# Three lists of adds instead of one, and a row of maxima stored by three DMAs, in a Flamingo stack

## The chip, the cores and the metric

The kernel runs on one core of a Trainium2 chip. The metric is the device time of one execution in microseconds (us), the median of several. All times below are of the kernel before the change. TensorE is called PE, VectorE DVE, ScalarE ACT, GpSimd POOL and SyncE SP. SP computes nothing: it issues DMAs, as POOL does for gathers.

## The reference, cut to what matters

A stack of four layers works on `x` (32 sequences of 128 tokens, 128 features) with a context `ctx` (32 x 128 x 256). Each layer adds a cross attention and a feed-forward part, both gated by a tanh:

```python
x = x + tanh(g_xattn[0]) * L0_xattn(ctx, layernorm(x))      # 16 heads
x = x + tanh(g_ffn[0])   * L0_ffn(layernorm(x))             # ternary weights, 128 -> 512
x = x + tanh(g_xattn[1]) * L1_xattn(layernorm(x), ctx)      # 16 heads
x = x + tanh(g_ffn[1])   * L1_ffn(layernorm(x))             # causal attention, 8 experts, top 2
x = x + tanh(g_xattn[2]) * L2_xattn(ctx, layernorm(x))      # 8 heads
x = x + tanh(g_ffn[2])   * L2_ffn(layernorm(x))             # 8 experts, top 2, gelu
x = x + tanh(g_xattn[3]) * L3_xattn(layernorm(x), ctx)      # norm, linear, rows of the context
x = x + tanh(g_ffn[3])   * L3_ffn(layernorm(x))             # quantised gate, up and down
```

Two pieces matter for the change. In each attention a softmax needs the largest score of every query row and head. And the second mixture of experts (L2_ffn) gives every token the sum of two experts' rows, each times its gate: `x[b] += w0 * y[row0] + w1 * y[row1]`.

## The kernel before, in words

**Planning.** `make_plan()` (L504) writes one list of steps, and each engine's program replays those steps in which it has a part, in that order. Every engine works its own list strictly in order, and a step that waits for a semaphore holds up all that stands behind it on that engine. The order is chosen by a list of side jobs and a clock per engine that is advanced by `reckon()` (L98), a table of durations in ns by kind of step. `chain()` (L582) makes each item of a list a side job as soon as the one before it has been planned; a job is taken when its `need` (tokens with an expected time) is due by the planner's clock, and a function that returns False is tried again some 600 ns later on that clock. `add()` (L599) puts items on a lane, a list that runs as one chain. The need of a chain's first item is read when the chain starts (L597).

**Row maxima of attention.** Scores of a sequence b are reduced on DVE (`max_parts`), and `max_rows` (planned by `m_turn`, L766) turns them with PE, copies them with ACT into `mT` (three parts of a number in bf16, 3 x H rows of 128 tokens) and has SP put them into rows 96 to 98 of the query tile Q8 (sync_program, L2870 to L2875). Row 96 + c holds part c of all H heads. PE's second pass over the scores, the one with 99 rows (Q has 96 + 3), can start only when this DMA has landed. The planner counts 650 ns of SP for it. SP also issues all the loads of the context parts (`K<-sc_k`, `Q<-sc_q`, `vraw<-in_ctx`) on the same queue.

```python
        dst = m.place(m.Q8, A.at(s.b // 2), H)[96:99, :].rearrange("c (h t) -> c h t", h=H)[:, :, o:o + 128]
        sp.wait_ge(s.use.drained, s.rows)
        load(f"m{s.k}", dst, m.mT[0:3 * H, s.k, :])
```

**Second mixture of experts and layer 3.** The sorted tokens are computed in blocks of 256 (PE: `block_up` Q,K and `block_down` WB; ACT: gelu; DVE: eviction L2346; SP: load of the block's tokens, store of its rows) in two halves h0 and h1 of 16 sequences. When all blocks of a half are stored, `fetch2(b)` has POOL gather the two rows of each of the tokens of b (two gathers of 128 rows, `DMA_INDIRECT`, L2739, into the buffer gy1k), and `add2(b)` plans `combine` (DVE, L2351, two instructions): X += gate * row, twice. The 16 combines of h0 lie beside the blocks of h1; those of h1 come at the very end, after all blocks.

Layer 3 works on groups g of four sequences, `own(g)`: x0 plans the norm statistics of X (DVE L2111, L2114), POOL makes the reciprocal root from them (L2754 to L2783, 9 instructions), ACT normalises (L2512), PE multiplies, DVE adds to U and X (`x3_add`, L2422 and L2423), a second norm follows, then the quantised feed-forward part: `quant_in` (DVE L2434 and seven small ones), `quant_int` (ACT L2651, L2653), `q_up` with Silu (ACT L2666, DVE L2453 and L2455), `q_scales` (DVE L2460 to L2464, five small ones), `h_quant` (DVE L2468), `q_down` (DVE L2473) and the store. `context(g)` makes, from the context, the rows that `x3_add` adds (`picks`, DVE L2408 and L2409; `up_scale`, DVE L2413, which PE's `psb<-VS,cst` waits for; `pick_rows`, L2417); all eight contexts lie beside the blocks of h1.

`half(h)` (L1691) starts the fetches of half h as one chain, puts own(g) of its four groups on lanes (two for h0, four for h1), where x0 is held back until sequence 4g + 3 has been added, and puts the 16 combines, b after b, on one chain of their own.

Of the kernel before, what the change touches and what calls it, by code (L numbers as in the profile page):

```python
# [97 lines left out]
def reckon(s):  # L98

    k = s.kind  # L100
    A = s.get("A")
    f = {
        "norm_in": lambda: (("dve", 450 * s.n), ("pool", {None: 2000 if s.rms else 1600, "second": 3200, "both": 4100}[s.twice])),
        "norm_out": lambda: ((s.by, (380 if s.by == "dve" else 290) * s.norm.n),),
        "transpose_x": lambda: (("pe", 220), ("act", 400)),
        "split": lambda: (("pool", 2250),) if s.which == 0 else (("dve", 1600),),
        "parts_store": lambda: (("sp", 1500 * len(s.dests)),),
        "rows_load": lambda: (("sp", 1100 if A.dh == 16 else 600),),
        "k_load": lambda: (("sp", 450),),
        "v_load": lambda: (("sp", 450),),  # L110
        "v_copy": lambda: (("dve", 330),),
        "scores": lambda: (("pe", 230 + (220 if A.bias_i is not None or A.causal else 0)), ("dve", 720)),
        "max_parts": lambda: (("dve", 1050),),
        "max_rows": lambda: (("pe", 130), ("act", 290), ("sp", 650)),
        "weights": lambda: (("pe", 230 + (220 if A.causal else 0)), ("act", 640 if A.bias_i is None else 720)),
        "sums": lambda: (("pe", 560 * len(s.blocks)),),
        "sums_copy": lambda: (("act", 620 if A.H == 16 else 400),),
# [69 lines left out]
class Plan:  # L187
# [70 lines left out]
    def dma(self, name, n=1):  # L258
        self.count[name] = self.count.get(name, 0) + 16 * n
        c = (name, self.count[name])  # L260
        self.at[c] = self.end + self.landing(name)
        self.fresh.append(c)
        self.made.append(c)
        return c

    def use(self, bank, by, fills=True):

        n = self.turn.get(bank, 0)
        self.turn[bank] = n + 1
        before = (f"free{bank}", n) if n else None  # L270
        full = self.inc("pe", f"full{bank}") if fills else None
        self.bank_free[bank] = self.inc(by, f"free{bank}")
        self.at[self.bank_free[bank]] = max(self.clock.values()) + 5000
        return Step(bank=bank, before=before, full=full, drained=self.bank_free[bank], by=by)
# [229 lines left out]
def make_plan():  # L504
    P = Plan()
    do, inc, dma, use, now = P.do, P.inc, P.dma, P.use, P.now
# [9 lines left out]
    def soon(fn, need=(), rank=2, tag=None, unit=None):  # L516

        at_ = next((i for i, x in enumerate(side) if x.rank > rank), len(side))
        side.insert(at_, Step(fn=fn, need=need, rank=rank, tag=tag, unit=(unit or fn).__qualname__))

    def run(x):
        side.remove(x)
        n = len(P.steps)
        x.fn()
        if len(P.steps) > n and "lambda" not in x.unit:
            starts[x.unit] = reckon(P.steps[n])[0][0]
# [13 lines left out]
    def later():  # L540

        c = ("later", len(P.at))
        P.at[c] = P.clock["pe"] + 600
        return c
# [31 lines left out]
    def misc():  # L576
        return soonest(range(8 - misc_turn[1], 8))
# [4 lines left out]
    def chain(fns, rank=2, tag=None):  # L582


        def part(i):
            return fns[i] if isinstance(fns[i], tuple) else (fns[i], None)

        def go(i):
            P.made = []
            if part(i)[0]() is False:  # L590
                soon(lambda: go(i), later(), rank, tag)
            elif i + 1 < len(fns):
                fn, need = part(i + 1)
                soon(lambda: go(i + 1), tuple(P.made) if need is None else need, rank, tag, fn)
            else:
                fns.append(None)
        soon(lambda: go(0), part(0)[1] or (), rank, tag, part(0)[0])  # L597

    def add(line, fns, rank=2):  # L599

        if not line or line[-1] is None:
            line[:] = fns
            chain(line, rank)
        else:
            line.extend(fns)
# [14 lines left out]
    mT_free = [None] * 4  # L620
# [126 lines left out]
    def attention(A, prep, finish, may=lambda p, what: True, hold={}):  # L747
        H, n_s, n_st, lag = A.H, A.n_s, A.n_st, A.lag
        prepped, ready_m, wait_pv, got, coming = {}, {}, [], {}, {}
# [16 lines left out]
        def m_turn(b, t):  # L766
            p, k = b // 2, b % 4
            u = use(misc(), "act")
            do("max_rows", A=A, b=b, k=k, need=t, use=u, free=mT_free[k], rows=prepped[p]["qk"], const=t_const)
            mcb_free[k] = u.full  # L770
            mT_free[k] = ready_m[b] = dma(f"dma_m{k}")

        def st_unit(b, i):
            p, b2 = divmod(b, 2)
# [580 lines left out]
    def combine(E, b, t):  # L1355
        d = inc("dve", "x")
        k = gy_at(E.i, b)
        do("combine", i=E.i, b=b, k=k, need=(t, x_done[b]), done=d)
        x_done[b] = u_done[b] = gy_free[E.i][k] = d
# [56 lines left out]
    def blocks2():  # L1416
        if "a2" not in after or "idx" not in E2.tables[1]:
            return False
        chain([*blocks(E2, 1, t_2["w"], after["a2"], misc), lambda: half(1)])
        return None  # L1420

    def end2(h):
        chain([table2] if h else [*blocks(E2, 0, t_2["w"], (after_f1, E1.done), misc), lambda: half(0), blocks2], 1 if h else 3)
# [251 lines left out]
    got2, added2 = {}, set()  # L1675

    def fetch2(b):
        k = gy_at(1, b)
        if any(gy_at(1, c) == k and c not in added2 for c in range(b)):
            return False  # L1680
        got2[b] = fetch(E2, b, after_a2)
        return None

    def add2(b):
        if b not in got2:
            return False
        combine(E2, b, got2[b])
        added2.add(b)
        return None

    def half(h):  # L1691
        if "units" not in L3:
            return False
        _, _, own, lane = L3["units"]
        if h:
            gy_free[1][8:] = [E2.done[1]] * 8
            lane(2, E2.done[1])
            lane(3, E2.done[1])
        chain([(lambda b=b: fetch2(b), ()) for b in range(16 * h, 16 * h + 16)], 1 + h)
        lanes = [[], []] if h == 0 else [[], [], [], []]  # L1700
        for g in range(4 * h, 4 * h + 4):
            first, *others = own(g)
            add(lanes[g % len(lanes)], [(lambda g=g, f=first: f() if 4 * g + 3 in added2 else False, ()), *others], 1)
        chain([(lambda b=b: add2(b), lambda b=b: got2.get(b, ())) for b in range(16 * h, 16 * h + 16)], 1)
        return None

    drain(lambda: not side)
# [1098 lines left out]
def sync_program(sp, plan, m, out):  # L2806
    io, S_ = m.io, sp.sems

    def load(name, dst, src):
        sp.e.dma_start(dst, src).then_inc(S_["dma_" + name], 16)  # L2810
# [59 lines left out]
    def max_rows(s):  # L2870
        A, H = s.A, s.A.H
        o = 128 * (s.b % 2)
        dst = m.place(m.Q8, A.at(s.b // 2), H)[96:99, :].rearrange("c (h t) -> c h t", h=H)[:, :, o:o + 128]
        sp.wait_ge(s.use.drained, s.rows)
        load(f"m{s.k}", dst, m.mT[0:3 * H, s.k, :])  # L2875

    def moe1_load(s):
        sp.wait_ge(s.need)
# [129 lines left out]
```

## Time and profile before

| what | us |
|---|---|
| median of three runs | 2088.48 |
| lowest and highest | 2086.0 and 2102.38 |
| the profiled execution | 2086.0 |
| its span, first to last instruction | 2084.2 |
| granted PE clock, mean | 0.869 of full speed |

The 1.8 us between the profiled time and the span lie before the first and after the last instruction. By the windows of the trace the stages are: attention of layer 0 from 45 to 300 us, its feed-forward part to 560, attention of layer 1 to 930, its causal attention to 1290, its experts' blocks to 1380, attention of layer 2 to 1650, blocks h0 of the second mixture to 1793, blocks h1 with the combines of h0 and own(0) to own(3) to 1952, and from there the fetches and combines of h1 and own(4) to own(7). "a to b" below is such a stretch from the span's start.

### The profile page before, as it was taken

How to read it: one execution, taken by the hardware profiler on the slowest of the kernel's cores; microseconds unless marked ns; L12 is line 12 of the kernel's file. 1: busy time of each engine (PE TensorE's matmuls, PEld its weight loads, DVE VectorE, ACT ScalarE, POOL GpSimd, SP SyncE). 2: the span in 40 equal slices, each digit the busy share in tenths (PEclk: the TensorE clock that was granted, in tenths of full speed). 3: DMA queues.
4: the chain of work that ended last, by engine and by line, in shares of the span. 5: the costliest groups of instructions: out<-in, count | busy, mean ns of one | idle time of the engine just before them, and what ended most of it. 6: DMA issues, size and time to landing. Idle time of an engine off the chain costs nothing.

```text
span 2084.2 us, 41972 instructions
## 1 busy us (share of the span) xinstructions
PE 1653.3 (79%) x14902; PEld 1176.7 (56%) x14902; DVE 1223.9 (59%) x3695; ACT 1055.3 (51%) x2173; POOL 717.8 (34%) x1202
## 2 busy tenths in 40 slices
PE   1778879999868889899998996767657687797544
PEld 0445547676646666665554675656434476686432
DVE  3657764444357777665777655355666542366666
ACT  3446643433146666554554564535343575486565
POOL 5454201200242323213455222452756530441460
PEclk9879989999978999888999999988655699898755
DMA  7647565400044645432222212254645122331100
GB/s 196 139 96 149 119 194 191 81 0 1 0 86 95 108 100 106 86 101 52 61 65 59 65 54 68 81 137 115 178 110 123 57 69 72 102 91 37 46 26 21
DMA packets 184762, 184.42 MB, mean 88 GB/s; under 512 B 24517, under 2 KB 172933, under 8 KB 178565
## 3 DMA queue, kind: packets, MB, share of 16 engines
q1 hardware_dynamic: 175548, 145.02, 30.0%
q10 hardware_dynamic: 816, 19.92, 3.0%
q0 software_dynamic: 8192, 16.79, 2.8%
q8 instruction: 122, 2.00, 0.4%
q14 instruction: 84, 0.68, 0.1%
HBM read 119.47 MB, written 80.74 MB: 96 GB/s over the span
## 4 chain that ended last, share of the span: by engine, by line
PE 28%; DMA 11%; DVE 10%; POOL 8%; issue 6%; ACT 4%; SPq 3%; DVEq 1%; ACTq 0%; POOLq 0%
PE psb L1765 19%; DMA vraw<-in_ctx 6%; PE psb L1764 4%; PE psb L1777 3%; SPq L2810 3%; POOL tok_rows L2733 3%; DVE mneg L2154 2%; DMA K<-tok_rows 1%; DMA Q<-mT 1%; DMA Q<-sc_q 1%; POOL WB L2739 1%; POOL KS L2739 1%; POOL K L2739 1%; DVE st L2111 1%; PE psb L1861 1%
## 5 line engine op out<-in xcount | busy, mean ns | idle before, releaser
L2154 DVE TENSOR_REDUCE mneg<-psb 128x4 f32<-128x512 f32 (+1 forms) x576 | 385.9, 684 | 199.8 <-PE psb L1765 196.4
L2533 ACT ACTIVATE HB<-psb 128x512 f32<-128x512 f32 x384 | 222.7, 596 | 174.7 <-PE psb L1765 172.3
L1765 PE MATMUL psb<-Q,K 99*128 99x128 bf16 (+1 forms) x1664 | 243.6, 280 | 53.0 <-DMA Q<-mT 45.3
L1765 PE MATMUL psb<-K,Q 96*128 96x128 bf16 x1280 | 182.2, 243 | 76.5 <-DMA Q<-sc_q 45.7
L1765 PEld LDWEIGHTS psb<-Q,K 99*128 99x128 bf16 (+1 forms) x1664 | 179.9, 132 | 96.9 <-issue 64.3
L2762 POOL TENSOR_SCALAR rs<-mv 128x2 f32<-128x2 f32 (+1 forms) x96 | 22.0, 229 | 574.9 <-DVE mv L2114 565.7
L2533 ACT ACTIVATE HB<-psb,bias 128x512 f32<-128x512 f32 x192 | 131.0, 683 | 124.6 <-PE psb L1765 120.5
L1765 PEld LDWEIGHTS psb<-K,Q 96*128 96x128 bf16 x1280 | 108.9, 108 | 133.7 <-issue 63.7
L1765 PE MATMUL psb<-HB,VA 128*9 128x128 f32 (+1 forms) x2560 | 145.3, 304 | 12.5 <-ACT OE L2538 12.1
L1765 PE MATMUL psb<-KS,Q 96*128 96x128 bf16 x1024 | 144.8, 231 | 10.1 <-DVE mneg L2154 10.1
L1765 PE MATMUL psb<-Q,KS 99*128 99x128 bf16 x1024 | 103.8, 225 | 2.7 <-DMA Q<-mT 2.6
L1765 PE MATMUL psb<-HB,VS 128*9 128x128 f32 (+1 forms) x2048 | 105.6, 279 | 0.3 <-ACT OE L2538 0.3
L1765 PEld LDWEIGHTS psb<-KS,Q 96*128 96x128 bf16 x1024 | 90.2, 103 | 25.2 <-DVE mneg L2154 12.9
L1765 PE MATMUL psb<-cnegb,identb 128*128 128x512 bf16 x256 | 102.5, 401 | 0.0
L1777 PE MATMUL psb<-cst,OE 128*128 128x128 f32 x480 | 90.8, 311 | 11.1 <-DVE next L2273 4.7
L1765 PEld LDWEIGHTS psb<-WB 128*128 128x128 f32 x768 | 95.8, 196 | 3.0
L1765 PE MATMUL psb<-WB 128*128 x768 | 95.3, 279 | 0.0
L2346 DVE TENSOR_TENSOR Q<-psb,HB 128x256 f32<-128x256 f32 x48 | 20.4, 425 | 124.9 <-PE psb L1765 102.1
L2733 POOL DMA_INDIRECT tok_rows<-HB,pidx x64 | 63.0, 984 | 76.9 <-DVE pidx L2276 59.1
L1765 PE MATMUL psb<-biasT,selbb 96*128 96x512 bf16 x192 | 88.7, 462 | 0.0
L1765 PEld LDWEIGHTS psb<-Q,KS 99*128 99x128 bf16 x1024 | 74.8, 101 | 22.2 <-issue 9.8
L2618 ACT ACTIVATE WB<-psb,cols 128x256 f32<-128x256 f32 x192 | 76.9, 477 | 14.2 <-PE psb L1765 12.2
(487 smaller groups left out, 3875.9 us busy)
## 6 DMA issues: line engine op xcount, KB each, us to landing
tok_rows<-in_zero ACTq DMA_DIRECT2D x16, 1152.0 KB, 32.7
K<-sc_k SPq DMA_DIRECT2D x32, 384.0 KB, 5.1
Q<-sc_q SPq DMA_DIRECT2D x32, 384.0 KB
sc_q<-comp SPq DMA_DIRECT2D x48, 192.0 KB, 3.6
K<-tok_rows SPq DMA_DIRECT2D x72, 128.0 KB, 2.1
sc_q<-comp SPq DMA_DIRECT2D x48, 128.0 KB, 3.4
vraw<-in_ctx SPq DMA_DIRECT2D x48, 128.0 KB, 6.9
KS<-sc_s SPq DMA_DIRECT2D x16, 384.0 KB
```

The source lines that it names most:

```text
L1764: return pe.e.matmul(out, w, x, start=start, stop=stop)
L1765: return pe.e.matmul(out, w, x, start=start, stop=stop, skip_group_check=True)
L1777: t = pe.e.transpose(o[:, 128 * j:128 * j + 128], src[:, 128 * j:128 * j + 128], ident)
L1861: pe.done(pe.e.transpose(PSB[s.use.bank][0:s.n, 0:128], m.otmp[:, s.k, 0:s.n], C("ident")), s.use.full)
L2111: t = v.step(e.bn_stats(m.st[:, s.k, j, :], src))
L2154: t = e.tensor_reduce(m.mneg[:, s.b % 4, s.i * A.per:(s.i + 1) * A.per], PSB[s.use.bank].rearrange("p (h k) -> p h k", h=A.per), AX.X, ALU ...
L2533: a.done(act(m.HB[:, s.slot, :], PSB[s.use.bank], ACT.Exp, bias=bz), s.use.drained)
L2618: t = act(h[:, 256 * (o + c):256 * (o + c) + 256], PSB[u.bank][:, 256 * c:256 * c + 256], ACT.Gelu, bias=m.cols[:, bass.ds(at_ + (m.col_at ...
L2733: e.indirect_dma_start(m.tok_rows, bass.IndirectOffsetOnAxis(ap=m.pidx[:, s.i, k, b:b + 1], axis=0), xf[:, 128 * s.j:128 * s.j + 128], Non ...
L2739: e.indirect_dma_start(m.gy[s.i][s.k][:, 128 * k:128 * k + 128], None, m.y_rows[s.i][s.b // 16], bass.IndirectOffsetOnAxis(ap=m.pidx[:, s. ...
L2762: then(e.tensor_scalar(r0, var, EPS, None, ALU.add))
L2810: sp.e.dma_start(dst, src).then_inc(S_["dma_" + name], 16)
```

## The change

It has three parts.

1. `reckon()` counts 1800 ns instead of 650 ns of SP for `max_rows`. No program has this number in it; it only moves the planner's clock, and so which side job is taken when.
2. The DMA of the row maxima becomes three, one for each of the rows 96, 97 and 98 of Q8, with a third of `mT` each. The semaphore is counted up by 48 instead of 16.
3. The chain of 16 combines is gone. Each group's lane now has the combines of its four sequences ahead of own(g), which is no longer held back by a test of its own.

```diff
@@ reckon
-        "max_rows": lambda: (("pe", 130), ("act", 290), ("sp", 650)),
+        "max_rows": lambda: (("pe", 130), ("act", 290), ("sp", 1800)),
@@ m_turn
-            mT_free[k] = ready_m[b] = dma(f"dma_m{k}")
+            mT_free[k] = ready_m[b] = dma(f"dma_m{k}", 3)
@@ half
-            first, *others = own(g)
-            add(lanes[g % len(lanes)], [(lambda g=g, f=first: f() if 4 * g + 3 in added2 else False, ()), *others], 1)
-        chain([(lambda b=b: add2(b), lambda b=b: got2.get(b, ())) for b in range(16 * h, 16 * h + 16)], 1)
+            add(lanes[g % len(lanes)], [*[(lambda b=b: add2(b), lambda b=b: got2.get(b, ())) for b in range(4 * g, 4 * g + 4)], *own(g)], 1)
@@ sync_program, max_rows
-        load(f"m{s.k}", dst, m.mT[0:3 * H, s.k, :])
+        for c in range(3):
+            load(f"m{s.k}", dst[c:c + 1], m.mT[c * H:c * H + H, s.k, :])
```

From L1702 on, lines of the changed kernel are 2 lower than those of the kernel before: the combine is L2351 before and L2349 after. The order moves at three places. In the attention of layers 0 and 1 only the one DMA becomes three (one pair of steps near the start of layer 0's attention changes places too).

The first place is DVE where the blocks of h1 begin. `dma_cx1` is the load of a context, `dma_gy1k` the gather of a sequence into buffer k (gy10 to gy17 for b0 to b7), K<-psb and K<-K,cst are `picks`, VS<-VS,rows is `up_scale`. Before:

```order
L2111 BN_STATS st<-xn 128x6 [waits dma_cx1]
L2111 BN_STATS st<-xn 128x6 x3
L2114 BN_AGGR mv<-st 128x2 [waits vector_step]
L2114 BN_AGGR mv<-st 128x2 x3
L2408 TENSOR_SCALAR K<-psb 128x512 [waits full3]
L2409 TENSOR_SCALAR K<-K,cst 128x512 [waits free3]
L2413 TENSOR_TENSOR VS<-VS,rows 128x512 [waits normed_act]
L2408 TENSOR_SCALAR K<-psb 128x512 [waits full0]
L2409 TENSOR_SCALAR K<-K,cst 128x512 [waits free0]
L2413 TENSOR_TENSOR VS<-VS,rows 128x512 [waits normed_act]
```

After:

```order
L2112 BN_AGGR mv<-st 128x2 x3
L2349 SCALAR_TENSOR_TENSOR X<-K,gk,X 128x128 [waits dma_gy14]
L2349 SCALAR_TENSOR_TENSOR X<-K,gk,X 128x128 [waits vector_step]
L2406 TENSOR_SCALAR K<-psb 128x512 [waits full2]
L2407 TENSOR_SCALAR K<-K,cst 128x512 [waits free2]
L2406 TENSOR_SCALAR K<-psb 128x512 [waits full4]
L2407 TENSOR_SCALAR K<-K,cst 128x512 [waits free4]
L2349 SCALAR_TENSOR_TENSOR X<-K,gk,X 128x128 [waits dma_gy10]
L2349 SCALAR_TENSOR_TENSOR X<-K,gk,X 128x128 [waits vector_step]
L2349 SCALAR_TENSOR_TENSOR X<-K,gk,X 128x128 [waits dma_gy11]
```

The combine of b4, the first item of the second lane, now stands ahead of the picks, and the combines of b0 to b3 stand between the picks and the up_scale; before, the first combine (b0) came thirteen rows behind the second up_scale. On PE, the matmul that waits for the up_scale (`psb<-VS,cst`) stands ahead of the up products of the second block of h1:

```order
L1763 MATMUL psb<-Q,K 128x256 [waits free5]
L1763 MATMUL psb<-Q,K 128x256
L1762 MATMUL psb<-VS,cst 128x512 [waits up_scaled]
L1775 MATMUL psb<-cst,K 128x128 [waits dma_xs12]
L1775 MATMUL psb<-cst,K 128x128
L1763 MATMUL psb<-Q,K 128x256 [waits free2,block_w,free0]
L1763 MATMUL psb<-Q,K 128x256 x3
```

The other place is DVE at the end, where the gathers of h1 have begun (gy10 to gy115 for b16 to b31). Before, after the last `q_up` of own(2) and own(3):

```order
L2455 TENSOR_REDUCE sc<-HB 128x1 [waits free5]
L2351 SCALAR_TENSOR_TENSOR X<-K,gk,X 128x128 [waits dma_gy10]
L2351 SCALAR_TENSOR_TENSOR X<-K,gk,X 128x128 [waits vector_step]
L2460 TENSOR_SCALAR sc<-sc 128x4 [waits q_max]
L2461 RECIPROCAL sc<-sc 128x4 [waits vector_step]
L2462 TENSOR_SCALAR sc<-sc 128x4 [waits vector_step]
L2463 RECIPROCAL sc<-sc 128x4 [waits q_scales]
L2464 TENSOR_SCALAR sc<-sc,small,tg 128x4 [waits vector_step]
L2351 SCALAR_TENSOR_TENSOR X<-K,gk,X 128x128 [waits dma_gy11]
```

After:

```order
L2453 TENSOR_REDUCE sc<-HB 128x1 [waits free1]
L2349 SCALAR_TENSOR_TENSOR X<-K,gk,X 128x128 [waits dma_gy10]
L2349 SCALAR_TENSOR_TENSOR X<-K,gk,X 128x128 [waits vector_step]
L2349 SCALAR_TENSOR_TENSOR X<-K,gk,X 128x128 [waits dma_gy14]
L2349 SCALAR_TENSOR_TENSOR X<-K,gk,X 128x128 [waits vector_step]
L2349 SCALAR_TENSOR_TENSOR X<-WB,gk,X 128x128 [waits dma_gy18]
L2349 SCALAR_TENSOR_TENSOR X<-WB,gk,X 128x128 [waits vector_step]
L2349 SCALAR_TENSOR_TENSOR X<-WB,gk,X 128x128 [waits dma_gy112]
L2349 SCALAR_TENSOR_TENSOR X<-WB,gk,X 128x128 [waits vector_step]
L2349 SCALAR_TENSOR_TENSOR X<-K,gk,X 128x128 [waits dma_gy11]
```

The four lanes' first combines (b16, b20, b24, b28) come first, then b17, b18, b19, b21, b22, b23, b25, b26, b27, one group of `q_scales`, b29, the other `q_scales`, the norm statistics of g4, b30, b31, and only then the eight `h_quant` of own(2) and own(3). The gathers themselves stay in the order of b. Before, the two `q_scales` followed b16 and b17, the statistics of g4 followed b19 and one `h_quant`, and b20 came after all eight. Behind that, POOL makes the first norms of all four groups, g4 to g7, one after the other; before, g4's second norm came after the first three. Between 1793 and 1952 us, the combines of b8 to b15 come after own(0) and own(1) instead of between their steps, and in the attention of layer 2 some steps of PE, DVE and ACT change places.

## Rows read from the trace of the kernel before

**Rows 1.** The page: busy time of each engine, share of the span, instructions.
```profile
PE 1653.3 (79%) x14902; PEld 1176.7 (56%) x14902; DVE 1223.9 (59%) x3695; ACT 1055.3 (51%) x2173; POOL 717.8 (34%) x1202
```

**Rows 2.** Waits, 45 to 300, then 560 to 930: us in total, times, longest.
```profile
PE psb L1765 <- DMA Q<-mT: 20.2, 15, 4.4
...
PE psb L1765 <- DMA Q<-mT: 25.2, 13, 9.0
```

**Rows 3.** Tile Q: duration of an issue in ns (min/median/max), first and last start.
```profile
L2810 SPq DMA_DIRECT2D Q<-mT x128: 697/732/1063, 52.9 to 1642.9; - x128
```

**Rows 4.** DMA, 254 to 257, in which only one mT transfer runs.
```profile
DMA packets 51, 0.01 MB, mean 4 GB/s; under 512 B 51, under 2 KB 51, under 8 KB 51
...
q1 hardware_dynamic: 51, 0.01, 1.9%
```

**Rows 5.** Layer 0's attention: timeline, then DMA of 155.5 to 165.
```profile
156.66 0.42 SPq L2810 DMA_DIRECT2D vraw<-in_ctx  x1
158.63 0.73 SPq L2810 DMA_DIRECT2D Q<-mT  x1
163.71 0.38 PE L1765 MATMUL psb<-Q,K 99*128 99x128 bf16 x4 [0.48 <-DMA Q<-mT]
...
q1 hardware_dynamic: 1323, 1.34, 74.5%
```

**Rows 6.** Layer 1's attention, timeline: start, us, instruction, idle before and releaser.
```profile
647.82 0.29 DVE L2149 COPY VA<-vraw 128x256 f32<-128x256 f32 x1 [1.69 <-DMA vraw<-in_ctx]
648.25 0.38 PE L1765 MATMUL psb<-Q,K 99*128 99x128 bf16 x4 [1.29 <-DMA Q<-mT]
```

**Rows 7.** Start of blocks h1, timeline; the DMA view's row of these gathers (us to landing).
```profile
1792.61 0.66 DVE L2408 TENSOR_SCALAR K<-psb 128x512 f32<-128x512 f32 x1
1795.21 1.11 POOL L2739 DMA_INDIRECT K<-y_rows,pidx  x1 [0.18 <-issue]
1806.19 1.89 PE L1765 MATMUL psb<-Q,K 128*128 128x256 f32 x8
1807.24 0.94 POOL L2739 DMA_INDIRECT K<-y_rows,pidx  x1 [0.30 <-DVE mv L2114]
1816.68 0.69 PE L1777 MATMUL psb<-cst,K 128*128 128x128 f32 x2 [3.09 <-DMA K<-tok_rows]
1817.16 3.05 PE L1765 MATMUL psb<-Q,K 128*128 128x256 f32 x8
1832.90 2.68 DVE L2351 SCALAR_TENSOR_TENSOR X<-K,gk,X 128x128 f32<-128x128 f32 x8
...
K<-y_rows,pidx POOLq DMA_INDIRECT x48, 2.6
```

**Rows 8.** Windows: length, busy (x) of PE, PEld, DVE, ACT, POOL; clock, DMA, GB/s.
```profile
1793.00:1952.00 159.00, 131.07 (x859) 111.51 (x857) 89.93 (x286) 112.15 (x255) 61.60 (x104) 0.89 0.23 68
```

**Rows 9.** The end, timeline.
```profile
1972.42 0.16 DVE L2460 TENSOR_SCALAR sc<-sc 128x4 f32<-128x4 f32 x1
...
1976.84 0.87 DVE L2111 BATCH_NORM_STATS2 st<-X 128x6 f32<-128x128 f32 x4
...
1986.06 0.94 POOL L2739 DMA_INDIRECT WB<-y_rows,pidx  x1 [0.31 <-issue]
...
1994.56 0.22 POOL L2762 TENSOR_SCALAR rs<-mv 128x4 f32<-128x4 f32 x1
1998.88 0.23 POOL L2762 TENSOR_SCALAR rs<-mv 128x4 f32<-128x4 f32 x1
2008.02 0.23 POOL L2762 TENSOR_SCALAR rs<-mv 128x4 f32<-128x4 f32 x1 [0.22 <-DVE mv L2114]
2012.94 0.69 DVE L2434 TENSOR_REDUCE sc<-Q 128x4 f32<-128x512 f32 x1 [0.39 <-ACT Q L2512]
2028.14 0.69 ACT L2666 ACTIVATE AT<-psb,sc 128x512 f32<-128x512 f32 x1
2030.39 0.69 DVE L2434 TENSOR_REDUCE sc<-KS 128x4 f32<-128x512 f32 x1
```

## The prediction, as it was put on record

> **What bounds the kernel now.** I read the page first: PE is busy for 79% of the span and DVE for 59% [rows 1], so most stages are PE's, and a change on another queue counts only where PE waits for it. Then the waits, because one DMA is changed: in the attention of layers 0 and 1 PE waits 20.2 and 25.2 us for the row maxima, 28 times, 9.0 us at most [rows 2]. That is all that part 2 can give, 45.4 us. Then the timeline at the two places where the order moves on DVE. Where the blocks of h1 begin, DVE is free after 1792.61 and the gathers start on POOL only at 1795.21 [rows 7]; PE is busy for 131.07 of the 159 us, so 28 us are idle [rows 8]. At the end no engine is full: the time is a chain of gathers, combines, POOL's norms of about 4.3 us each (1994.56 to 1998.88) and the quantised part [rows 9].
>
> **Part 1, the planner's 1800 ns.** It issues nothing. What it moves lies in layer 2's attention, where instructions of PE, DVE and ACT change places and none is added. Waits for mT are not seen there by the view of waits. No row prices such a shuffle; the nearest is the longest single wait for a DMA in rows 2, so I bound it by one such wait lost or won, 9 us either way, and take 0, since each engine has the same work before the same end.
>
> **Part 2, three DMAs for one.** One transfer alone has 51 pieces, 48 of data and three more, which I read as completions: three engines with 17 each [rows 4]. They take 1.9% of 16 engines for 3 us, which is 0.91 us of engine time, 0.30 us on each of three. Spread over 16 engines three transfers of 16 pieces would need 6 pieces on each, 0.11 us, so some 0.2 to 0.25 us can go from each wait. In layer 0 the wait is long for another reason: at 155.5 to 165 us the queue's engines are 74.5% busy with loads of the next pair, and PE starts 5.1 us after the issue (158.63 to 163.71) [rows 5]. A transfer spread over all engines stands behind the same loads. So I count 0.25 us for each of the 15 waits of layer 0, -4 us, and nothing for the 13 of layer 1: there DVE is held up in the same way by `vraw` (1.69 us at 647.82) right before PE starts at 648.25 [rows 6], so that load is what comes late.
>
> The engine split is an assumption that the Trainium skill has a rule for (DMA: Bandwidth & Descriptors, "Why a DMA increments its semaphore by 16 and not by 1"): a DMA uses the largest number of engines up to 16 that divides the slowest dimension, leaving out those of size 1, on both sides. For 3 rows against 48 that is 3, which the 51 pieces of rows 4 bear out; for one row, taken as 16 heads, against 16 rows it is 16, and the sum keeps its -4 us.
>
> The other reading is that a transfer into one partition stays on one engine. Three of them on the same engine would be 48 pieces of about 18 ns (0.30 us by 17), 0.86 us in place of 0.30, and over 28 waits +16 us.
>
> The issue: one mT DMA holds SP for 0.73 us [rows 3], a `vraw` load for 0.42 us [rows 5]. If each third is like the latter, the last is issued 1.26 us after the first starts, 0.5 us later than now; if like the former, 2.19, 1.46 us later. No row shows a third alone. I take 0.5 us, and let it count in four waits (those in which nothing else is on the queue, an estimate), +2 us. The bounds of part 2 are -45.4 (every wait goes) and 28 x 1.46 = +41 us (every wait grows by two whole issues). The next steps on SP come later by as much; they are loads that are issued several us ahead of their use [rows 5].
>
> **Part 3, first place.** DVE stands at b4's combine from about 1793.3. Its second gather is the tenth on POOL, issued at 1807.24, and lands 2.6 us later, at 1809.8 [rows 7]: a stand of 16.5 us in which DVE does nothing. Behind it are queued b4's combine (0.67 us, as 8 instructions take 2.68), two picks of some 1.3 us (two instructions of 0.66 each), the combines of b0 to b3 (2.7) and the first up_scale (0.7): 1809.8 + 0.7 + 2.6 + 2.7 + 0.7 = 1816.5. PE's matmul for the up_scale stands ahead of the up products of block 1, which start at 1806.19 now and would start about 1.2 us behind the up_scale, at 1817.7: +11.5 us. After such an idle time PE's clock is low: the same eight matmuls take 3.05 us at 1817.16, behind a wait of 3.09 us, and 1.89 us at 1806.19 [rows 7], +1.2 us. Against this, the 3.09 us wait for a load of tokens is then over before PE comes to it. 11.5 + 1.2 - 3.1 = 9.6, I take +10 us. The bounds are 0, if the 28 idle us of the stretch [rows 8] take it up, and +17, if the whole stand reaches the end.
>
> **Part 3, second place.** Now DVE does b16, two scale groups, the combines to b19 and the statistics of g4 by 1976.84 [rows 9], far ahead of POOL, which has gathers to issue until 1994.5. After the change it waits for b28's second gather, the 26th, issued at 1986.06, landed at 1988.7. Then come eleven combines (b28, b17 to b19, b21 to b23, b25 to b27, b29) of 0.67, 7.4 us; two scale groups, 2.0 us (1972.42 to 1976.84 holds them, three combines of 0.67 and one instruction of 0.4); statistics, 0.87 and some 0.4: 1999.4. So POOL's first norm of g4 starts at 1999.4 and not at 1994.56, +4.8 us. All four first norms now stand together, 4 x 4.3 us, so g4's second norm can't start before 2016.7, where it starts at 2008.02 now; its quant_in comes 4.9 us behind it (2012.94), at 2021.6: +8.7 us [rows 9]. From the last quant_in (2030.39) the work on DVE is the same in both, 15 of the 16 eviction pairs, the scales, sixteen h_quants and q_downs, so I carry +9 us to the end. Bounds: +4.8 (only the later first norm counts, as the others' second norms come close behind one another) and +13 (a second group is held up by one more norm of 4.3).
>
> **Sum.** Against the profiled 2086.0: -4 + 2 + 0 + 10 + 9 = +17, 2103. The median shown is 2088.48, 2.5 above the profiled run, so I predict 2105.5 us.
>
> **The rivals.**
> - The stand is absorbed. PE has 28 us of idle in the stretch of h1 [rows 8], ACT and DVE have more, and the combines of h0 are wanted only by own(0) to own(3). For it: after the stand many loads and contexts are ready at once. Against it: PE is the busiest engine there, and its idle pieces are short. 2105.5 - 10 = 2095.5.
> - The clock makes it dearer. After the long idle PE stays at its lower clock for longer than one product: the 1.89 us product takes 3.05 [rows 7]. If the eight products and downs that follow each lose 1.2 us, it is 10 us more, 2115.5, and with the +17 of the first place up to 2122.
> - The ring was the brake (the other side, faster). If the waits for mT come from three engines having 17 pieces each behind loads, and the maxima slip through 16 engines, all 45.4 us of rows 2 go and not 4: 2105.5 - 41.4 = 2064. Its place is the second pass of scores in layers 0 and 1; it decides the sign from some 21 us of the 45.4 on. Against it: all 16 engines carry the same loads [rows 5], and vraw is as late [rows 6].
> - SP's issue is the brake. If each third costs the full 0.73 us, on the path each time, part 2 is +41 and not -2: 2148.5. For it: the issue takes 0.73 us [rows 3], longer than its transfer's 0.30. Against it: SP is idle between pairs for most of the time.
> - The change doesn't do what it says: the 1800 ns could leave the order alone. It does for the attention of layer 1; this is worth nothing by itself.
>
> **How the numbers follow.** About what can be told from no change here is 1%, 20.9 us, that is 2067.6 to 2109.4. The chances: my forecast (2097 to 2117) 0.45, absorbed 0.20, clock 0.18, faster 0.07, SP's issue (wholly or half, from 2125 on) 0.10. The forecast's 0.45 has 0.30 below 2109.4 and 0.15 above. So slower by over 1% is 0.15 + 0.18 + 0.10 = 0.43, faster by over 1% 0.07, within 1% 0.50. The range leaves out the better part of the two rare cases: 2080 to 2135; the forecast's own is 2097 to 2117.
>
> **What would show it.** Right: in the profile after, DVE has one stand of 15 us or more near 1793 that ends on a gather, PE's up products of block 1 come about 11 us later, and a stand of DVE ends near 1988 on b28's gather; mT has 384 issues, and the waits for it in layers 0 and 1 sum to about 40 to 45 us; the stretch to 1380 us is within 5 us of now. Wrong: if that stretch is shorter or longer by over 10 us, part 2 is mis-sized; if h1's stretch is as long as now in spite of the stand, the first place is; if the last part is not 5 to 13 us longer, the second is.

## The result, and the profile after the change

| | us | ratio to the kernel before, 95% interval |
|---|---|---|
| kernel before, same chip | 2087.24 | |
| changed kernel | 2149.33 (2146.74 to 2157.78) | 1.0287 [1.0232, 1.0343] |
| changed kernel, again on another chip (e6) | 2148.24 | 1.0253 [1.0205, 1.0301] |

The change makes the kernel 2.5 to 2.9% slower, 56 to 62 us. The prediction was 2105.5 us with a range to 2135.

The page of the changed kernel shows the same work in a longer span (2142.4 for 2084.2 us), with PE busy for 25 us more [rows 1]:

```profile
span 2142.4 us, 42233 instructions
PE 1678.5 (78%) x14899; PEld 1192.4 (56%) x14902; DVE 1221.5 (57%) x3695; ACT 1054.0 (49%) x2173; POOL 715.9 (33%) x1202
```

I split the spans by issues of SP, which exist in every variant: the last `vraw` issue of layer 0 and the first and last of layer 1 (after the feed-forward part), the first of layer 2, the last store of h0 and the last store of h1. Each half has 24 blocks and so 24 stores. The last store of h0 is the third issue of this row of the timeline, before and after:

```profile
1783.67 5.81 SPq L2810 DMA_DIRECT2D y_rows<-Q  x3
...
1819.73 5.79 SPq L2808 DMA_DIRECT2D y_rows<-Q  x3
```

The pieces are differences of these starts, in us:

| kernel | layer 0 att. | layer 0 ffn | layer 1 att. | layer 1 rest | layer 2 att. and h0 | blocks h1 | the end |
|---|---|---|---|---|---|---|---|
| before | 244.9 | 349.5 | 271.3 | 517.2 | 406.3 | 162.3 | 132.7 |
| before, second profile (e5) | 250.9 | 349.5 | 277.9 | 513.4 | 409.1 | 162.6 | 132.8 |
| changed | 273.2 | 352.9 | 283.7 | 517.9 | 397.5 | 177.8 | 139.4 |
| changed, second profile (e6) | 277.6 | 357.1 | 282.4 | 517.5 | 398.6 | 179.3 | 138.5 |

Two profiles of one kernel differ by up to 7 us in a piece ahead of layer 2, and by 3 us or less from there on. Layer 0's attention is 22 to 33 us longer, layer 2's with h0 8 to 12 us shorter, the blocks of h1 are 15 to 17 us longer and the end 6 to 7 us.

In layer 0 most of the growth is PE's own. The windows from the span's start to that last `vraw` issue, before and after, in the form of [rows 8]:

```profile
0.00:244.90 244.90, 165.00 (x1961) 100.25 (x1962) 149.44 (x400) 118.29 (x209) 117.55 (x205) 0.92 0.66 145
...
0.00:273.20 273.20, 187.08 (x1958) 112.95 (x1959) 148.49 (x403) 118.99 (x209) 117.50 (x205) 0.83 0.59 130
```

PE is busy for 22 of the 28 us more, with the same matmuls, at a mean granted clock of 0.83 of full speed instead of 0.92. The second profiles agree: 169.8 us at 0.88 (e5), 185.6 us at 0.82 (e6). In this stage the longer waits for the maxima and the lower clock go together; no run separates which of them brings how much. In the blocks of h1 it is otherwise: there PE is busy for the same time, 131.95 and 132.02 us, and what is added is idle time.

```profile
1789.20:1951.50 162.30, 131.95 (x864) 112.16 (x864) 93.66 (x303) 111.65 (x254) 63.27 (x108) 0.89 0.23 69
...
1825.20:2003.00 177.80, 132.02 (x863) 111.74 (x864) 92.94 (x304) 111.69 (x254) 61.72 (x108) 0.87 0.21 63
```

Waits, 45 to 330 us and then 590 to 962 us of the changed kernel (us in total, times, longest), beside [rows 2]:

```profile
PE psb L1763 <- DMA Q<-mT: 36.1, 18, 5.0
...
PE psb L1763 <- DMA Q<-mT: 34.1, 14, 8.2
```

They grow by 16 and 9 us. Tile Q, issues of SP (ns, min/median/max), beside [rows 3]:

```profile
L2808 SPq DMA_DIRECT2D Q<-mT x384: 502/590/1699, 53.5 to 1684.9; - x192
```

A third of the maxima takes SP 0.59 us, not a third of 0.73. A turn holds it 1.78 us instead of 0.73, 1.05 us more, 128 times. The DMA view of 253 to 256 us, in which one turn's three transfers run alone, beside [rows 4]:

```profile
DMA  0000000000000000120000000210000001100000
GB/s 0 0 0 0 0 0 0 0 0 0 0 0 0 0 0 0 21 28 7 0 0 0 0 0 0 35 21 0 0 0 0 0 0 24 28 4 0 0 0 0
DMA packets 96, 0.01 MB, mean 4 GB/s; under 512 B 96, under 2 KB 96, under 8 KB 96
```

A slice is 75 ns. The 96 pieces are three times 16 of data and 16 completions. Each transfer is over in some 0.2 us, and they follow 0.6 us apart, as SP issues them. This agrees with the rule of the Trainium skill (DMA: Bandwidth & Descriptors, "Why a DMA increments its semaphore by 16 and not by 1") that the prediction weighed, 16 engines for each third. The landings follow the issues, not the spread. PE starts its pass 3.0 us after the first of these issues (timeline):

```profile
256.10 0.38 PE L1763 MATMUL psb<-Q,K 99*128 99x128 bf16 x4 [0.60 <-DMA Q<-mT]
```

Where loads stand ahead, the time from a turn's first issue to PE's start is longer: of layer 0's waits 11 have over 5 us, before and after, and their median is 6.5 us for 5.7 before. In layer 1 it is 8.4 for 7.7. The waits under 5 us in layer 0 are 7, for 4 before.

The start of blocks h1, timeline of DVE and PE, beside [rows 7]:

```profile
1845.11 0.74 DVE L2349 SCALAR_TENSOR_TENSOR X<-K,gk,X 128x128 f32<-128x128 f32 x2 [16.38 <-DMA K<-y_rows,pidx]
...
1848.01 2.68 DVE L2349 SCALAR_TENSOR_TENSOR X<-K,gk,X 128x128 f32<-128x128 f32 x8
1850.61 0.68 DVE L2411 TENSOR_TENSOR VS<-VS,rows 128x512 f32<-128x512 f32 x1
...
1851.35 2.08 PE L1762 MATMUL psb<-VS,cst 128*128 128x512 f32 x2 [17.09 <-DVE VS L2411]
```

DVE stands 16.38 us before b4's combine, then does the picks and b0 to b3, and PE has stood 17.09 us when the up_scale is done. The end, timeline of DVE and POOL, beside [rows 9]:

```profile
2029.33 0.74 DVE L2349 SCALAR_TENSOR_TENSOR X<-WB,gk,X 128x128 f32<-128x128 f32 x2 [4.63 <-DMA WB<-y_rows,pidx]
2039.33 0.74 DVE L2349 SCALAR_TENSOR_TENSOR X<-WB,gk,X 128x128 f32<-128x128 f32 x2 [9.26 <-DMA WB<-y_rows,pidx]
2039.98 3.98 DVE L2349 SCALAR_TENSOR_TENSOR X<-K,gk,X 128x128 f32<-128x128 f32 x12
...
2049.99 0.22 POOL L2760 TENSOR_SCALAR rs<-mv 128x4 f32<-128x4 f32 x1 [4.56 <-DVE mv L2112]
2055.56 0.23 POOL L2760 TENSOR_SCALAR rs<-mv 128x4 f32<-128x4 f32 x1
2059.88 0.23 POOL L2760 TENSOR_SCALAR rs<-mv 128x4 f32<-128x4 f32 x1
2064.20 0.23 POOL L2760 TENSOR_SCALAR rs<-mv 128x4 f32<-128x4 f32 x1
```

DVE waits 4.63 us for b24's gather and 9.26 for b28's, POOL has gathers issued by 2045.4 and waits 4.56 us more for the statistics of g4, and the four first norms stand together.

### The profile page after: what moved, and what is told of

Same layout as the page of the kernel before. It is cut to its first block, busy times and chain, and to the rows that moved or that the text cites. A ratio compares the mean times of both kernels' runs of the same rounds, so it can differ in the third digit from the quotient of the medians.

```text
span 2142.4 us, 42233 instructions
## 1 busy us (share of the span) xinstructions
PE 1678.5 (78%) x14899; PEld 1192.4 (56%) x14902; DVE 1221.5 (57%) x3695; ACT 1054.0 (49%) x2173; POOL 715.9 (33%) x1202
## 4 chain that ended last, share of the span: by engine, by line
PE 28%; DVE 9%; DMA 9%; POOL 9%; issue 7%; ACT 5%; SPq 4%; DVEq 1%; ACTq 0%; POOLq 0%
PE psb L1763 20%; PE psb L1762 4%; DMA Q<-mT 4%; SPq L2808 3%; PE psb L1775 3%; POOL tok_rows L2731 2%; DMA vraw<-in_ctx 2%; POOL KS L2737 2%; DMA K<-tok_rows 1%; POOL K L2737 1%; DVE mneg L2152 1%; DVE X L2349 1%; DVE st L2109 1%; PE psb L1859 1%; ACT HB L2531 0%
## 5 line engine op out<-in xcount | busy, mean ns | idle before, releaser
L1763 PE MATMUL psb<-Q,K 99*128 99x128 bf16 (+1 forms) x1664 | 250.9, 287 | 75.4 <-DMA Q<-mT 70.2
L1763 PEld LDWEIGHTS psb<-Q,K 99*128 99x128 bf16 (+1 forms) x1664 | 186.3, 136 | 123.4 <-issue 96.1
L1763 PE MATMUL psb<-K,Q 96*128 96x128 bf16 x1280 | 190.3, 252 | 82.3 <-DMA Q<-sc_q 43.7
L1763 PEld LDWEIGHTS psb<-K,Q 96*128 96x128 bf16 x1280 | 114.4, 112 | 138.5 <-issue 62.0
L1763 PE MATMUL psb<-HB,VA 128*9 128x128 f32 (+1 forms) x2560 | 151.4, 316 | 10.2 <-ACT OE L2536 9.8
L1763 PE MATMUL psb<-KS,Q 96*128 96x128 bf16 x1024 | 148.2, 234 | 11.9 <-DVE mneg L2152 11.5
L1763 PE MATMUL psb<-biasT,selbb 96*128 96x512 bf16 x192 | 93.7, 488 | 0.0
```

Of the source, the lines that this page charges most:

```text
L1763: return pe.e.matmul(out, w, x, start=start, stop=stop, skip_group_check=True)
```

## The experiments

Each has three rounds against the kernel before on the same chip. That kernel's own median was 2091 to 2099 us on these chips, so ratios are compared, not times.

### The parts, and a control

e1 is part 2 alone (the hunks of m_turn and sync_program), e2 part 3 alone (the hunk of half), e14 part 1 alone, e15 parts 1 and 2, e5 the kernel before, e6 the changed kernel.

e1: 

> Part 2 alone: three DMAs for the row maxima, every order as before. In the changed kernel the attention of layers 0 and 1 is some 44 us longer. Theory S (SP's issue: three issues hold SP 1.78 us where one held it 0.73) and theory R (the rings: a transfer over 16 engines lands when the slowest of them has come through the loads) both put the whole of this on part 2: about 2087 + 44 = 2131 us (2125 to 2137). If the 1800 ns or the one pair of steps that it moves has a share (theory O), it is below 2120 us.

e2: 

> Part 3 alone: the lanes with the combines, one DMA and 650 ns. By the stand of DVE before the gathers and the later norms at the end, which the changed kernel shows as some 16 us in the blocks of h1 and 6 at the end: 2100 to 2110 us. If these only come with the order that part 1 makes (rival), under 2095 us.

e5: 

> The kernel before itself, once more: a second profile of it. The first profile (2086.0 us) has the attention of layer 1 some 10 us shorter than e1 to e4 have it, even e2, in which nothing is changed there. Theory N (that stage and the blocks of h1 vary from execution to execution by about 10 us, and the first profile was a short one): this profile's stages differ from the first by 5 to 15 us, with a median ratio of 1.00. If they don't, part 3 and the extra DMAs reach back into layer 1 in a way that I can't name.

e6: 

> The changed kernel itself beside the same runs. Parts 2 and 3 alone gave +47 us (e1) and +25 us (e2). If they add up, it is 2160 to 2180 us or a ratio of 1.03 to 1.035; if what one part adds is hidden in the other (the loads and tables that DVE's stand waits for), it is near e1, a ratio of 1.024 to 1.028.

e14: 

> Part 1 alone, the planner's 1800 ns; no DMA and no combine is changed. In both profiles of the changed kernel the stretch from the start of layer 2's attention to the last store of h0 is 6 to 11 us shorter than in e1, which has the order of before. If that is part 1's order, the ratio is 0.994 to 0.998 (some 8 us faster). If it is the stage's own scatter, 1.000.

e15: 

> Parts 1 and 2, without the lanes. What the changed kernel has over this is part 3 in its real order, which by its profiles is some 12 us in the blocks of h1 and 6 at the end, 18 us: then this is at 1.016 to 1.020 where the changed kernel was at 1.025 to 1.029. If part 3 costs nothing in this order, it is at 1.025.

| run | median us | ratio, 95% interval | layer 0 att. | layer 1 att. | layer 2 att. and h0 | blocks h1 | the end |
|---|---|---|---|---|---|---|---|
| e1, part 2 | 2146.25 | 1.0246 [1.0198, 1.0293] | 274.8 | 280.7 | 414.7 | 164.6 | 132.1 |
| e2, part 3 | 2124.19 | 1.0112 [1.0057, 1.0167] | 244.4 | 281.0 | 409.4 | 182.2 | 139.4 |
| e5, control | 2091.50 | 0.9994 [0.9968, 1.0021] | 250.9 | 277.9 | 409.1 | 162.6 | 132.8 |
| e14, part 1 | 2078.56 | 0.9925 [0.9893, 0.9956] | 252.6 | 273.3 | 392.9 | 161.9 | 132.8 |
| e15, parts 1 and 2 | 2117.30 | 1.0123 [1.0079, 1.0166] | 270.4 | 287.2 | 394.0 | 161.4 | 132.7 |

What follows: part 2 alone costs nearly as much as the whole change (+2.5%). Part 3 alone costs 1.1%, and in the order that it has with parts 1 and 2 it costs 1.3 to 1.6% (e6 and the first comparison against e15). By the profiles it lies in the blocks of h1 and the end, 23 us against e15. Part 1 gives time back: 0.75% alone and 1.2% on top of part 2 (e1 to e15), where layer 2's attention and h0 fall from 414.7 to 394.0 us.

Several expectations were missed. e1 came out above its 2131 us (2125 to 2137), as a ratio by little, and e2 at the upper end of its 2100 to 2110 us. e14's gain was larger than the 0.2 to 0.6% expected, and by that e15 fell below its 1.016. e6's ratio fits the branch in which parts 2 and 3 hide in one another, but the runs give another reason: the two add up, and part 1 takes its gain off. e5 shows the scatter of a stage that I had suspected: layer 1's attention 6.6 us longer than in the first profile, with no change in the median.

e1 also costs where PE doesn't wait for the maxima. Layer 2's attention with h0 takes 403.6 to 409.4 us in the six profiles with the order of before and one issue for each turn (before, e2, e5, e11, e12, e16), and 409.5 to 414.7 us in the eight that issue three (e1, e3, e4, e7 to e10, e13), 5 us more in the mean.

### What of three DMAs is dear

The stand-ins keep the whole DMA of the maxima and put two small ones beside it. In e3, e4, e7 and e9 they have 16 rows:

```diff
@@ e3: sync_program, max_rows
+        for _ in range(2):
+            load("spare", m.spare[n], m.identb[0:16, :])
         load(f"m{s.k}", dst, m.mT[0:3 * H, s.k, :])
@@ e4: the two behind that line
@@ e7, e9: as e3, e4, on the semaphore m{s.k}; dma(f"dma_m{k}", 3) in m_turn
@@ e8, e10: as e7, e9, with m.spare[n, 0:3] and m.identb[0:3, :]
@@ e13: as e9, to Q8[99:101] from m.mT[c * H:c * H + H, s.k, :]
```

(`n` counts the extra DMAs, each has its own 4 KB of unused memory.) The expectations call an engine's part of the queue a ring. SP's queue has 175548 packets before, 183740 in e3 and 177084 in e8 and e10: 32 for each DMA of 16 rows, as for a third in layers 0 and 1, and 6 for each of 3 rows, which I read as three engines.

e3: 

> The kernel before, its one DMA of the maxima whole, with two DMAs of 16 rows that nobody waits for (a piece of a constant to unused memory) issued on SP right ahead of it. Theory S: the maxima's DMA is issued 1.0 to 1.2 us later and SP is held as long as with three parts, so about as slow as part 2 alone, 2120 to 2137 us. Theory R: the maxima still go over three rings, so most of the 44 us is not there: under 2105 us.

e4: 

> The same two extra DMAs, but right behind the one of the maxima, which is issued and lands as before. SP is held as long as in e3. If the price is the later landing of the maxima alone (S1), this costs little: under 2100 us. If it is SP's time, which pushes back the loads and stores behind it (S2), it costs nearly as much as e3, 2115 to 2135 us. Theory R: both e3 and e4 near 2087 to 2100 us.

e7: 

> As e3 (two extra DMAs of 16 rows ahead of the whole one of the maxima), but they count on its semaphore, so that PE waits for them too. Theory R (a DMA over all 16 rings lands late, behind the loads on the fullest of them): the price goes up from e3's 19 to 27 us to that of part 2 alone, ratio 1.020 to 1.026. Theory S (SP's time alone): as e3, ratio 1.010 to 1.014.

e8: 

> As e7, but the extra DMAs have 3 rows each, which go over three rings like that of the maxima. Theory R: as e3, ratio 1.010 to 1.014. If three completions on one semaphore are what is late, whatever the rings (theory C), it is as slow as e7.

e9: 

> The one DMA of the maxima, and right behind it two DMAs of 16 rows to unused memory that count on its semaphore: e4 with PE waiting for the two as well. In the changed kernel PE starts 0.8 us later after the first issue (6.5 us in the median for 5.7 in layer 0, 8.5 for 7.7 in layer 1), and e3 and e7, whose extra DMAs go first, don't show that. Theory R (a transfer over 16 rings, issued last behind the loads, lands late): PE's waits for Q<-mT grow as in e1 and the ratio goes from e4's 1.005 to 1.015 to 1.025. Theory P (only pieces written into one row of Q8 are late, not those of a wide transfer as such): as e4, ratio 1.003 to 1.010.

e10: 

> As e9, but the two extra DMAs have 3 rows. Theory R: no more than e8, ratio 1.000 to 1.008. If what counts is only that the last issue comes later (theory S1), it lies two thirds of the way from 1 to e9.

e13: 

> As e9, but the two extra DMAs carry a third of the maxima each, from mT into rows 99 and 100 of Q8, which no product reads: the very transfers of the changed kernel, behind the whole one. Their issues should take 0.59 us each like the thirds of e1, for 0.43 in e9, and hold SP for 1.95 us. If the 18 us between e9 (ratio 1.0137) and e1 (1.0246) are this longer issue, or pieces written into one row of Q8 (theory P, which this does not tell from it), the ratio is 1.022 to 1.030. If it stays at 1.011 to 1.018, neither is the cause.

"SP held" is the median time from a turn's first issue to the end of its last, "to PE" the medians from the first issue to PE's start over PE's waits for the turn in layers 0 and 1; behind it stands how many of layer 0's waits are under 5 us.

| run | extra DMAs | ratio, 95% interval | SP held, us | to PE, us | under 5 us | layer 0 att. |
|---|---|---|---|---|---|---|
| before | none | 1 | 0.73 | 5.4, 7.7 | 4 of 15 | 244.9, 250.9 |
| e8 | 3 rows, ahead, waited for | 1.0049 [1.0025, 1.0074] | 1.36 | 3.8, 7.9 | 13 of 25 | 248.5 |
| e4 | 16 rows, behind, not waited for | 1.0054 [1.0025, 1.0083] | 1.71 | 5.8, 7.8 | 3 of 15 | 257.8 |
| e3 | 16 rows, ahead, not waited for | 1.0131 [1.0071, 1.0191] | 1.58 | 5.4, 8.0 | 11 of 23 | 253.3 |
| e7 | 16 rows, ahead, waited for | 1.0147 [1.0112, 1.0182] | 1.58 | 5.5, 8.2 | 9 of 21 | 260.1 |
| e10 | 3 rows, behind, waited for | 1.0123 [1.0086, 1.0160] | 1.58 | 5.5, 8.1 | 8 of 20 | 262.0 |
| e9 | 16 rows, behind, waited for | 1.0137 [1.0110, 1.0165] | 1.71 | 6.2, 8.3 | 7 of 19 | 269.2 |
| e13 | thirds into Q8, behind, waited for | 1.0199 [1.0164, 1.0235] | 2.02 | 6.4, 8.6 | 4 of 16 | 271.9 |
| e1 | thirds instead of the whole | 1.0246 [1.0198, 1.0293] | 1.79 | 6.5, 8.8 | 3 of 16 | 274.8 |

The medians of layer 0 mix turns behind loads with turns on an empty queue, so the count beside them matters as much. The last column is of one execution: e4's took 2118.1 us at a median of 2110.3, e7's 2105.9 at 2124.5.

Three things follow. First, extra issues that nobody waits for cost something: e4 is 0.5% slower, with the maxima issued ahead of them as before. PE waits 5 to 8 us more for the maxima in layer 0 (28.1 us for 20.2 and 23.3) and no more in layer 1 (24.6 for 27.8 and 24.6). Whether it is SP's time or the small transfers themselves, e4 doesn't tell apart. Second, a later last landing costs more: e9 differs from e4 only in that PE waits for the two, 1.0137 for 1.0054. Third, behind the maxima the width isn't what is dear: e10, over three engines, costs what e9 does over sixteen, where theory R had 1.008 at most. Ahead of them e8 costs a third of what e7 does (1.0049 for 1.0147); it also holds SP for a shorter time. Neither the time that SP is held nor the width orders all eight rows, and the expectations of e3, e8 and e9 hit none of their branches; e10's 1.0123 lies above both of its own, with S1's 1.009 just inside the interval.

The issue takes longer with more pieces, but the same shape also takes longer behind the issue of the maxima than ahead of it. The tile view of e3 (16 rows, ahead), e8 (3 rows, ahead), e10 (3 rows, behind) and e13:

```profile
L2811 SPq DMA_DIRECT2D spare<-identb x256: 302/409/2319, 52.6 to 1668.1; - x128
```

```profile
L2811 SPq DMA_DIRECT2D spare<-identb x256: 231/260/2659, 52.5 to 1654.6; - x128
```

```profile
L2811 SPq DMA_DIRECT2D spare<-identb x256: 247/380/798, 53.2 to 1684.2; - x128
```

```profile
L2810 SPq DMA_DIRECT2D Q<-mT x384: 522/623/1409, 52.7 to 1696.4; - x192
```

e13, with two true thirds behind the whole, comes to 1.0199, below the 1.022 that I expected at least, although it holds SP longer than e1 does. Its interval overlaps that of e1. So the true thirds, with their longer issues and their writes into Q8, make about half of the step from e9 to e1; which of the two it is, and what the rest is, stays open.

The clock has its share in all of these. Over the whole span PE is busy for 1653.3 and 1657.1 us in the two profiles of the kernel before (granted clock 0.869 and 0.867), for 1689.2 us in e1 (0.853) and for 1655.9 us in e8 (0.874), with the same matmuls. So 32 to 36 us of e1's price are PE's own time at a lower clock. The runs show that it goes with the longer waits, and not what the waits would cost without it.

### The maxima on another queue

```diff
@@ scalar_program, max_rows, behind the copy to mT (e11; e16 and e18 for s.A.name == "a0" alone)
+        a.wait_ge(s.use.drained, s.rows)
+        a.e.dma_start(dst, m.mT[0:3 * H, s.k, :]).then_inc(a.sems[f"dma_m{s.k}"], 16)
@@ sync_program
-        load(f"m{s.k}", dst, m.mT[0:3 * H, s.k, :])
```

e11: 

> The kernel before with its one DMA of the maxima issued by ACT, right behind the copy that makes mT, so that it is on a queue of its own and SP issues 128 DMAs less. If the waits for mT are time behind the loads on SP's queue, most of the 45 us of waits in layers 0 and 1 go and the time is 2050 to 2080 us, less what ACT's 128 issues cost; if they come from engines that are busy whatever the queue, it stays at 2080 to 2095 us; if ACT's issue (0.7 us each, and ACT is busy for half of these stages) is what decides, it is slower than 2095 us.

e16: 

> e11's DMA on ACT's queue in layer 0's attention alone, where e11's profile is 10 to 16 us shorter than the control to the end of that stage; the other three stages as before, which keeps away the 15 us that e11 loses in the causal attention of layer 1. If the gain is kept to the end: ratio 0.990 to 0.995, faster than both kernels. If it is given back in the stage behind (theory: PE's feed-forward part hides it), 0.998 to 1.002.

e18: 

> e16 with part 1's 1800 ns: the maxima on ACT's queue in layer 0, SP's one DMA elsewhere, the order of e14. If the two gains (0.9946 and 0.9925) lie in different stages and add up: ratio 0.984 to 0.990, about 2065 us. If they are one gain seen twice: 0.991 to 0.995.

e11: 2110.55 us, 1.0050 [1.0028, 1.0071]. e16: 2081.21 us, 0.9946 [0.9921, 0.9971]. e18: 2068.76 us, 0.9888 [0.9843, 0.9933], the fastest of all, faster than both kernels. Waits of e16, 45 to 290 us, for 20.2 in [rows 2]:

```profile
PE psb L1765 <- DMA Q<-mT: 3.6, 8, 0.9
```

ACT's issue is as long as SP's (tile Q of e16):

```profile
L2531 ACTq DMA_DIRECT2D Q<-mT x32: 728/729/1411, 51.8 to 257.4; - x32
```

So 0.73 us on ACT, which is busy for half of this stage, buys the maxima a way past SP's queue: layer 0's attention takes 232.2 us in e16, for 244.9 and 250.9. In layer 1's attention ACT's queue buys nothing: with e11 PE waits 33.7 us for the maxima there (560 to 962 us), for 27.8 before in that window. That fits the prediction's reading that `vraw` is what comes late in layer 1. The rest of layer 1, with its causal attention, takes 537.6 us in e11 for 513.4 to 517.2, and the gain is lost; why was not taken apart. With e14 e16's gain adds up, as expected.

### The adds that wait on DVE

e12 is e2, e17 the changed kernel, each with one test more in add2:

```diff
+        if P.ready(got2[b]) > max(P.clock["pe"], P.clock["dve"]) + 100:
+            return False
         combine(E2, b, got2[b])
```

e12: 

> Part 3 alone as in e2, with one more test in add2: it returns False, and is tried again, until the gather is due by the planner's clock. DVE then has no combine ahead of the gathers. If the stand of DVE before the first gathers (16.4 us in e2, with 17.0 us of PE behind it) is what makes part 3 slow, this is within 1% of the kernel before, ratio 0.995 to 1.005; if the order of the adds in lanes is bad in itself, it stays at 1.008 to 1.015.

e17: 

> The changed kernel, all three parts, with e12's test in add2 (a combine is planned only when its gather is due). If the combines that stand on DVE ahead of their gathers are the whole price of part 3, this falls from the changed kernel's ratio of 1.025 to 1.029 to e15's 1.012 (1.008 to 1.016). If the lanes cost something else in this order, it stays above 1.018.

e12: 2104.28 us, 1.0024 [0.9997, 1.0050], from e2's 1.0112. e17: 2121.08 us, 1.0131 [1.0089, 1.0172], where e15, without the lanes, has 1.0123. From the last store of h0 to the end e17 takes 298.0 us, for 317.2 and 317.8 in the changed kernel and 294.1 in e15. So the price of part 3 is in combines that are put on DVE before their gathers are due; the lanes as such cost nothing that stands clear of the intervals. The waits of DVE in e2, 1790 to 1990 us, show the stand and PE's behind it as in the changed kernel:

```profile
PE psb L1762 <- DVE VS L2411: 17.0, 1, 17.0
...
DVE X L2349 <- DMA K<-y_rows,pidx: 16.4, 1, 16.4
```

## Why the prediction was wrong

**Part 2, the issue, is the step that failed.** The prediction took -4 us for the spread and +2 for SP, "0.5 us, and let it count in four waits". Alone the part costs 2.46%, about 50 us. Its own sign of being wrong was a stretch to layer 2's attention that is off by over 10 us; it is 36 to 52 us longer. Four things in that step were off.
- The price of one turn: a third was priced like a `vraw` load, 0.42 us; it takes 0.59, so SP is held 1.05 us more and not 0.5.
- The number of turns: four of 28 waits was an estimate with no row behind it. PE's waits for the maxima grew by 25 us in all, to 70.2 us (40 to 45 were expected), with 32 waits in place of 28. In e8, turns on an empty queue, few of which PE had waited for before, become waits once the landing is a little later.
- The premise of the bounds, that a change on SP's queue counts only where PE waits for that DMA: layer 2's attention with h0, in which PE doesn't wait for the maxima, is 5 us longer in the mean when there are three issues for each turn. SP issues in all 128 turns, and the bound of +41 us was of 28 waits.
- The clock, which the prediction left out of part 2: PE's own matmuls take 32 to 36 us longer in e1, 15 to 20 of them in layer 0's attention, at a lower granted clock.

**The spread, -4 us.** The transfers are shorter, 0.2 us each on sixteen engines as assumed, and it is worth nothing here, since they follow one another at the pace of SP's issue.

**Part 1, 0 us within 9.** It gives 0.75% alone, about 16 us, and 1.2% together with part 2. The shuffle of layer 2's attention was outside my bound, on the good side. The profiles put it in layer 2's attention and h0 (13 to 16 us alone, 21 us from e1 to e15), but which of the moved steps gives it was not taken apart and stays open.

**Part 3, first place, +10 us.** The mechanism was right and the term too small. The stand of DVE was foreseen as 16.5 us and measures 16.38; PE stood 17.09 us. PE's up products of block 1 start 28.4 us behind the last store of h0 instead of 17.0, 11.4 us later for the 11.5 foreseen, but the blocks of h1 are 15 to 17 us longer as a whole. Where the remaining 4 to 6 us lie was not followed. The eight matmuls behind the stand took 2.25 us (at 1853.64) and not 3.05.

**Part 3, second place, +9 us.** The end is 6 to 7 us longer. DVE waits 9.26 us for b28's gather, and g4's first norm comes 4.5 us later behind the last gather, for 4.8 foreseen. The four first norms stand together, and g4's second norm comes 27.3 us behind the last gather instead of 14.5, 12.8 us later and not 8.7. But the last quant_in is 21.7 us ahead of the end, for 24.9 before, so part of it is made up for. The sum of the two places, 19 us, was near what the profiles show, 22 us against the kernel before, and below the 27 to 34 us between e15's ratio and those of the changed kernel; e17 shows that these adds are the cause.

**The rival that named the clock** (2115.5 us and more, chance 0.18) looked for it in the blocks of h1, where PE is busy for the same time as before. It came in layer 0's attention, behind part 2.

**The rival that named SP's issue** (2148.5 us, chance 0.10) comes out at the measured time, but not by its own terms: it had 0.73 us for each third in 28 waits. The runs show 0.59 in all 128 turns and a lower clock, some 50 us, with part 3 on top and part 1 taking back 26; that the sum meets 2148.5 is luck. Its mechanism deserved more of the chance; the row that spoke for it was 0.73 us of issue against 0.30 of transfer.

## What to carry to other kernels

Count a DMA by its issue as well as by its transfer: cut in three it held the issuing engine 2.4 times as long here (1.78 us for 0.73), and a stage in which no engine waits for the DMA itself grew too, by 5 us. A small, urgent DMA that stands behind big loads may be better put on another engine's queue than cut up: here it paid in one stage (e16) and not in all (e11). And a longer wait of PE can cost more than itself, as PE's matmuls were longer too in the stage in which it waited more: compare its busy time and its granted clock, stage by stage.

In a planned order, an item whose need is read before it exists counts as ready. Where the engine works in order, one such item ahead of its data stops everything behind it. One test at planning time took the cost away here.

## What the runs showed that I had not expected

SP's issue time depends on shape: in the medians 0.26 us for 3 rows to memory (0.38 when they stand behind the issue of the maxima), 0.41 for 16 rows to memory (0.43 behind), 0.59 for 16 rows into one row of SBUF, 0.73 for 48 rows into three. A third of the pieces saved only 0.14 of 0.73 us. And ACT takes 0.73 us for the whole one as SP does, so moving a DMA to it is no cheaper, only out of the queue.
